# Feature array of a DLRM tower with the items' group index innermost

## The edit

The axes of `xT` are put in another order: the index of the group of four (`q`, 32 values) becomes the innermost one, where it was the outermost behind the tile. Copies into `xT` thus write runs of 32 adjacent elements in place of single elements 512 bytes apart. The Gram products read their weights and columns 128 bytes apart in place of adjacent ones. Values, instructions, engines and the order of the program are as before.

```diff
-        xT = sb("xT", [P, TILES, QUADS, 4, SLOTS])
+        xT = sb("xT", [P, TILES, 4, SLOTS, QUADS])
...
             if s[0] == "dense":
-                return (xT[:, :, :, :, 0].rearrange("p t q j -> p t j q"),
+                return (xT[:, :, :, 0, :],
                         src[:].rearrange("p (t j q) -> p t j q", t=TILES, j=4))
             if s[0] == "onehot":
-                return (xT[:, :, :, :, 1 + s[1]].rearrange("p t q j -> p t j q"),
+                return (xT[:, :, :, 1 + s[1], :],
                         src[:].rearrange("p (t j q) -> p t j q", t=TILES, j=4))
...
-            return (xT[:, t, :, :, s0:s0 + n].rearrange("p q j s -> p s j q"),
+            return (xT[:, t, :, s0:s0 + n, :].rearrange("p j s q -> p s j q"),
                     src[:, 0:n * P].rearrange("p (s j q) -> p s j q", s=n, j=4))
...
-            nc.vector.memset(xT[:, :, :, :, FEATURES:SLOTS], 0.0).then_inc(pads_zeroed, 1)
+            nc.vector.memset(xT[:, :, :, FEATURES:SLOTS, :], 0.0).then_inc(pads_zeroed, 1)
...
-                        quad = xT[:, t, first_quad + q, :, :]
+                        quad = xT[:, t, :, :, first_quad + q]
                         last = nc.tensor.matmul(gram[region][:, q, 0:4 * FEATURES], quad, quad[:, :, 0:FEATURES],
                                                 start=True, stop=True)
```

## The program it belongs to

```python
x = concat([dense[:, None, :], rows], axis=1)        # (512, 27, 128)
g = einsum("bfd,bgd->bfg", x, x)
z = concat([dense, g[:, iu, ju], dense], axis=1)     # iu, ju: upper triangle without the diagonal
h = relu(z @ W1 + b1); h = relu(h @ W2 + b2); y = h @ W3
```

## The kernel as it stood

| | |
|---|---|
| time, median of 3 runs | 149.85 us (149.59 to 150.7) |
| the profiled execution: time, span | 150.51 us, 148.8 us |
| mean granted TensorE clock | 0.943 |
| busy: PE, PEld, DVE, ACT | 129.1, 108.1, 86.9, 82.1 us |
| Gram products (L550) | 256 instructions, 31.9 us |
| feature copies on ACT (L407) | 24, 24.2 us |
| feature copies on DVE (L475) | 4, 3.7 us |

### One profiled run, no edit

One profiled execution on the slowest core, in us unless ns is written; L12 is line 12 of the kernel. 1 busy time (PEld: TensorE's weight loads), 2 busy tenths in 40 slices (PEclk: granted clock), 3 DMA queues, 4 the chain that ended last, 5 costly groups with the idle time before them and its releaser, 6 DMA issues.

```text
span 148.8 us, 2098 instructions
## 1 busy us (share of the span) xinstructions
PE 129.1 (87%) x766; PEld 108.1 (73%) x766; DVE 86.9 (58%) x165; ACT 82.1 (55%) x151; POOL 58.9 (40%) x71
## 2 busy tenths in 40 slices
PE   5959998999999999979917999998891899799991
PEld 5847775666666666759907999796890898699880
DVE  6499999999999999911370136306236004336212
ACT  5298999999998999624262137014226012334310
POOL 5715564745555407374654547456470000000000
PEclk9978999999999999999985699999999569999999
DMA  4884633543462990110212012120110000000000
GB/s 123 316 301 144 194 83 129 178 132 105 158 191 50 346 276 19 40 51 21 52 37 57 18 35 53 35 56 25 46 35 18 4 0 0 0 0 4 0 0 3
DMA packets 4953, 12.41 MB, mean 83 GB/s; under 512 B 1568, under 2 KB 1828, under 8 KB 4943
## 3 DMA queue, kind: packets, MB, share of 16 engines
q1 hardware_dynamic: 3000, 8.32, 16.3%
q0 software_dynamic: 1920, 3.94, 10.6%
q10 hardware_dynamic: 22, 0.02, 0.1%
HBM read 12.27 MB, written 0.00 MB: 82 GB/s over the span
## 4 chain that ended last, share of the span: by engine, by line
PE 74%; ACT 15%; issue 7%; DVE 2%; POOL 0%; POOLq 0%; ACTq 0%; DVEq 0%
PE bank L521 24%; PE gram L550 22%; PE bank L570 11%; ACT xT L407 6%; PE bank L582 5%; ACT pairs L390 4%; PE gram L504 3%; PE bank L492 3%; PE bank L567 3%; PE bank L533 2%; ACT distance L369 2%; ACT parts L359 2%; DVE stage L442 1%; ACT stage L383 1%; ACT onehot L373 0%
## 5 line engine op out<-in xcount | busy, mean ns | idle before, releaser
L278 POOL DMA_INDIRECT gath<-in_tbl,idx x60 | 57.6, 961 | 51.2 <-DMA gath<-in_tbl,idx 37.1
L521 PE MATMUL bank<-onehot,parts 128*128 128x512 f32 x176 | 46.5, 411 | 3.8 <-issue 2.8
L431 DVE TENSOR_SCALAR onehot<-gram,row 128x512 fp32r<-128x512 f32 x66 | 45.4, 746 | 0.7 <-issue 0.7
L521 PEld LDWEIGHTS bank<-onehot,parts 128*128 128x128 f32 x176 | 32.7, 194 | 15.0 <-issue 5.8
L550 PE MATMUL gram<-xT 128*128 128x108 f32 x256 | 31.9, 289 | 7.0 <-ACT xT L407 7.0
L550 PEld LDWEIGHTS gram<-xT 128*128 128x128 f32 x256 | 31.3, 205 | 7.8 <-ACT xT L407 6.9
L407 ACT COPY xT<-bank 128x512 f32<-128x512 f32 (+1 forms) x24 | 24.2, 1041 | 13.8 <-PE bank L533 8.5
L442 DVE COPY_PREDICATED stage<-overlaid,gram 128x416 f32<-128x416 int32 x16 | 9.9, 617 | 31.5 <-ACT stage L383 30.4
L383 ACT COPY stage<-gram 128x448 f32<-128x448 f32 x16 | 8.5, 533 | 25.7 <-PE gram L550 21.2
L570 PE MATMUL bank<-pairs,wp 128*128 128x128 f32 (+1 forms) x128 | 19.1, 298 | 0.0
L570 PEld LDWEIGHTS bank<-pairs,wp 128*128 128x128 f32 (+1 forms) x128 | 17.9, 215 | 0.0
(11 more groups left out here) (36 smaller groups left out, 63.6 us busy)
## 6 DMA issues: line engine op xcount, KB each, us to landing
table<-in_tbl SPq DMA_DIRECT2D x11, 512.0 KB, 3.9
gath<-in_tbl,idx POOLq DMA_INDIRECT x60
wp<-in_w_pairs SPq DMA_DIRECT2D x1, 512.0 KB
w_sb<-in_w SPq DMA_DIRECT2D x1, 512.0 KB, 7.3
wp<-in_w_pairs SPq DMA_DIRECT2D x1, 384.0 KB
dense_sb<-in_dense SPq DMA_DIRECT2D x1, 256.0 KB
wd<-in_w_dense_a SPq DMA_DIRECT2D x1, 256.0 KB, 6.8
wd<-in_w_dense_b SPq DMA_DIRECT2D x1, 256.0 KB, 8.7
```

Source lines behind the costliest of these rows:

```text
L278: nc.gpsimd.indirect_dma_start(gath[:, t % 2, s, :], None, tables[GATHERED[s]], bass.IndirectOffsetOnAxis(idx[:, t * TABLES + GATHERED[s]: ...
L431: last = nc.vector.tensor_scalar(onehot[:, i % 2, c, :], bcast_bank(i, "vector"), row[:, c:c + 1], None, ALU.is_equal)
L521: last = nc.tensor.matmul(dst[:], parts[:, i % 2, part, c * DIM:(c + 1) * DIM], onehot[:, i % 2, c, :], start=(c == 0 and part == 0), stop ...
```

## Forecast, written ahead of the run

It took VectorE to bound the one-hot phase, and the last copies and all 256 Gram instructions to be on the chain. With strided reads hidden, 149.85 less 2.6 to 2.9 gave 147.1 us; range 145.5 to 175 us.

## On the chip

Slower: a run takes 18.5% more time than it did.

| | before | after |
|---|---|---|
| time, median of 10 runs | 150.14 us | 177.98 us (177.53 to 179.44) |
| ratio | | 1.1852, 95% interval 1.1815 to 1.189 |
| span of the profiled execution | 148.8 us | 176.3 us |
| Gram products, four stages together | 32.06 us | 61.87 us |

The change made the kernel 18.5% slower.

What follows compares the result with a forecast made beforehand.

Steps and rivals of the forecast that it cites:

- plain fp32, in its two passes: Gram products: taken as likelier that TensorE feeds columns slowly enough to hide the stride, leaving 115 ns an instruction.
- Break-even: Gram products: 2.6 us of copy gain over 256 instructions is lost if each takes 10 ns more.
- about twice: Gram products: strided reads pay like ScalarE's writes, 115 to some 220 ns, 27 us, about 174 us; slower chance 0.43.
- the strided reads of the Gram banks: Copies out of the Gram banks: reading PSUM with a stride pays nothing visible, 533 ns for 448 elements.
- 2.6 to 2.9 us: Whole kernel: the gain taken off 149.85 us; about 2.6 of it from 5.65 us at the four Gram entries.
- the 0.47 and 0.37 forecast: First two entries to the Gram products: savings in us on last copies of 1.02 and 0.81 us.
- 0.88 us each: Third and fourth entries to the Gram products: saving on last copies of 1.91 us at each.

## Afterwards

### Why the prediction was wrong

The forecast was 147.1 us with a range of 145.5 to 175; measured were 177.98 us against 150.14, ratio 1.1852. It put 0.49 on a gain and 0.43 on a loss.

**The step that failed** was that plain fp32, in its two passes (32 products of a stage are 64 instructions), feeds TensorE slowly enough to hide reads 128 bytes apart. It doesn't. The main cause of the measured outcome is the strided reads of the Gram products: a stage of 64 instructions went from 7.38 to 15.46 us, 115 to 242 ns each, and the four stages from 32.06 to 61.87 us, all on the chain of waits. With the new copies kept and the Gram products reading adjacent elements (and so multiplying other vectors, in the same number and sizes) the kernel took 147.73 us, with stages of 7.4 us at the full clock as before; so the reads are the loss, and the copies are not part of it.

**Which operand.** The forecast spoke of columns. Both pay, and the weights pay more, because there are more of them: weights strided alone gave 222 ns an instruction (175.26 us), columns strided alone 189 ns (165.62 us). Divided by 128 and 108 elements, a strided element takes 1.73 and 1.75 ns. The excesses over 115 ns, 107 and 74, don't add: both strided have 126. That fits two streams fetched side by side, of which the longer nearly sets the pitch; 20 ns of the 242 stay unexplained. To stay hidden, 128 weights would have had to come in 115 ns, 0.90 ns each, about half of the 1.73 measured. Break-even was 10 ns an instruction; the reads cost 126.

**How it could have been read before.** ScalarE's copies to places 512 bytes apart showed a price for elements that lie alone in SBUF, the memory of the feature array: 512 elements in 1062 ns and 384 in 816 give 1.92 ns for each further one. Carried over to reads, 128 weights give 246 ns. That it comes so close to 242 is in part luck, as the weights alone made 222; but it points the right way. The forecast priced this case as "about twice", 220 ns and 174 us, and ranked it second on nothing but its guess about the two passes: the strided reads of the Gram banks, which it set beside this case, lie in PSUM, another memory, as it said itself. The upper end of the range, 175 us, was this rival's own time with 1 us of room; the rival's 27 us of loss turned out to be 29.8, and so the range missed by 3 us although the mechanism had been named.

**The clock showed the bound.** Before, the stage with granted clock 0.74 took 9.81 us against 7.38 at 1.00. After, clocks of 0.86 to 1.00 gave 15.46 to 15.48 us alike, and with strided weights alone 0.77 and 1.00 gave 14.22 and 14.20. Here, stages whose time ignored TensorE's clock were waiting for their operands. Strided columns alone did follow the clock: 12.11 us at 1.00, 12.81 at 0.82. That fits too: at clock 0.50 products with adjacent operands took about 210 ns each (22 in 4.62 us, before), more than the 189 of strided columns and less than the 222 and 242 of the other two.

**What the copies were worth.** The forecast was 2.6 to 2.9 us. With the copies changed and the reads adjacent, 150.2 us became 147.73 (ratio 0.9847, 95% interval 0.9745 to 0.9948), and the span of the profiled execution fell by 3.2 us, from 148.8 to 145.6. The sum comes near the forecast, but its terms don't, so the agreement is in part luck. At the first two entries to the Gram products the copy on the chain fell by 0.43 and 0.32 us, close to the 0.47 and 0.37 forecast. At the third and fourth, 0.88 us each were forecast; the time from the end of the second layer's products to the first Gram product fell from 2.69 us to 2.33 and 2.34, so by 0.36 and 0.35. There two copies on ScalarE had followed each other without a break, 1.91 us together. At the third entry the two of 0.59 us now have 0.29 us of waiting between them and 0.39 behind; at the fourth one of 0.59 is left on the chain, behind 1.32 us of transpositions where 0.45 had stood. The four entries make 1.5 us. Most of the rest lies between the third and the fourth stage, where 15.75 us became 14.08 at a granted clock of 0.88 in place of 0.78; the fully changed kernel, with the same copies, took 15.47 there at 0.69. And with the new copies and the columns read in adjacent pairs, its full-clock stages again 7.38 us long, the kernel took 148.21 us where the kernel before, beside it, took 147.30, one run each. So what the copies are worth beyond the 1.5 us at the entries is not shown.

**What kind of stride costs.** A step of 132 bytes instead of 128 gave 237 ns and 176.09 us, so it isn't the power of two. Columns in adjacent pairs 256 bytes apart, beside adjacent weights, gave 115 ns; both operands 8 bytes apart gave 121 ns (148.21 and 149.94 us, where the kernel before took 147.30). So for columns distance itself is free as long as a second wanted element lies beside the first; for weights only the steps of 8, 128 and 132 bytes were run. The Trainium skill says on its page "Advanced Engine Details and Errata", section SBUF Cachelines, that SBUF has cachelines of 16 bytes and that it needs "at least two hits on a cacheline to absorb SRAM access latency". These runs agree: two elements in 16 bytes cost 0 and 6 ns an instruction, one cost 126. The length of 16 bytes itself was not measured here, as no run had steps between 8 and 128 bytes.

### What to carry to other kernels

A layout is paid on both sides: 28 copies made 0.2 to 0.5 us cheaper, mostly where other work set the pace, were bought with 126 ns on each of 256 instructions that are all on the chain. Before moving a stride from the writer to TensorE, multiply the elements of the longer operand, weights included, by the price of a lone element (1.74 ns here, in plain fp32, for each of a product's two instructions) and compare with the pitch of the products. With both operands strided the pitch was another 20 ns above that. Where every second element was wanted, in both operands, nearly all of the price was gone (121 ns); adjacent pairs of columns cost nothing that showed (115 ns).

### What the runs showed of the hardware that was not expected

- TensorE took 1.73 ns for a lone fp32 element of SBUF as weight and 1.75 ns as column. Strided weights took the same at either clock, 14.20 us a stage at granted clock 1.00 and 14.22 at 0.77; strided columns took 12.11 at 1.00 and 12.81 at 0.82.
- Every second element is nearly as good as adjacent ones: 121.3 against 115.3 ns an instruction.
- The costs of strided weights and strided columns overlap in good part: 222 and 189 ns alone, 242 together. Where the 20 ns above 222 come from is open.
